# A third wait at each chunk's start: holding GpSimd's gathers until the gather ahead of the previous chunk's last has landed

**Trace summary.** The page is one execution under the profiler, slowest core; times in us unless marked ns, Lnnn a source line. Parts: engine busy times, 40 slices in busy tenths (PEclk is TensorE's granted clock), DMA queues, the critical chain, the costliest instruction groups (busy, mean ns, idle before and its releaser), DMA issues. The chain is left out here.

```text
span 3851.0 us, 51204 instructions
## 1 busy us (share of the span) xinstructions
PE 3057.6 (79%) x16304; PEld 2667.2 (69%) x16304; DVE 1182.7 (31%) x2874; ACT 400.5 (10%) x1010; POOL 2481.7 (64%) x2784
## 2 busy tenths in 40 slices
PE   4777777777878777887878878887888888888885
PEld 4666666666767666666666666766777777877775
DVE  5222222222223222222222222333433444443313
ACT  1000000000000000000000000000212122211332
POOL 5666666666666666666666666666666666666343
PEclk9777787777778777777777777666988899889998
DMA  7344344333334333333333333333555555555775
GB/s 184 121 122 121 120 134 124 120 121 120 122 119 138 97 95 94 96 97 94 96 93 97 95 94 114 94 95 115 178 162 179 190 190 185 171 175 183 247 257 195
DMA packets 276975, 524.33 MB, mean 136 GB/s; under 512 B 60783, under 2 KB 180331, under 8 KB 276716
## 3 DMA queue, kind: packets, MB, share of 16 engines
q0 software_dynamic: 121152, 331.40, 28.6%
q1 hardware_dynamic: 154396, 190.17, 15.4%
q10 hardware_dynamic: 1296, 1.24, 0.1%
HBM read 458.71 MB, written 63.91 MB: 136 GB/s over the span
## 5 line engine op out<-in xcount | busy, mean ns | idle before, releaser
L703 POOL DMA_INDIRECT arena<-rows_dram,arena x2396 | 2284.0, 953 | 1145.5 <-issue 620.6
L1888 PE MATMUL bank<-arena 128*128 128x128 f32 x4836 | 1205.5, 358 | 679.0 <-DMA arena<-rows_dram,arena 628.0
L1888 PEld LDWEIGHTS bank<-arena 128*128 128x128 f32 x4836 | 932.5, 241 | 926.5 <-DMA arena<-rows_dram,arena 632.2
L1487 DVE TENSOR_TENSOR arena<-arena,bank 128x256 f32 x807 | 338.9, 420 | 2215.7 <-PE bank L1892 2167.6
L1892 PE MATMUL bank<-arena 128*128 128x128 f32 x4836 | 869.8, 329 | 2.7 <-issue 2.7
L1892 PEld LDWEIGHTS bank<-arena 128*128 128x128 f32 x4836 | 800.3, 244 | 1.3 <-issue 0.7
L1748 PE MATMUL bank<-arena 128*128 128x256 f32 x2400 | 605.8, 393 | 3.1 <-DVE zcol L1502 2.9
L1748 PEld LDWEIGHTS bank<-arena 128*128 128x128 f32 x2400 | 447.8, 199 | 52.8 <-issue 3.7
L1406 DVE TENSOR_TENSOR arena<-bank,arena 128x1408 f32<-128x1408 f32 x222 | 355.4, 1603 | 9.9 <-issue 9.9
L1802 PE MATMUL bank<-arena 128*128 128x128 f32 x1152 | 150.1, 287 | 0.0
L1802 PEld LDWEIGHTS bank<-arena 128*128 128x128 f32 x1152 | 147.0, 205 | 1.0
(11 more groups left out here) (227 smaller groups left out, 1504.5 us busy)
## 6 DMA issues: line engine op xcount, KB each, us to landing
arena<-in_L_ffn_W_dram SPq DMA_DIRECT2D x112, 512.0 KB, 4.5
arena<-in_L_ffn_W_dram SPq DMA_DIRECT2D x44, 1024.0 KB, 7.0
arena<-rows_dram,arena POOLq DMA_INDIRECT x2418, 2.8
xs_dram<-zslot SPq DMA_DIRECT2D x25, 1224.0 KB, 5.9
arena<-xs_dram SPq DMA_DIRECT2D x56, 136.0 KB, 3.0
rows_dram<-arena SPq DMA_DIRECT2D x50, 128.0 KB, 1.8
arena<-in_L_gnn_weights_dram SPq DMA_DIRECT2D x6, 1024.0 KB, 11.1
arena<-ys_dram SPq DMA_DIRECT2D x8, 640.0 KB, 7.9
```

Of the source, the lines that this page charges most:

```text
L703: nc.gpsimd.indirect_dma_start(out=gath[:, slot, :], out_offset=None, in_=rows_dram[l], in_offset=bass.IndirectOffsetOnAxis(ap=idx_ring[:, ...
L1487: nc.vector.tensor_tensor(acc, acc, edge_sum(l, q).rearrange("p (k r n) -> p k r n", k=KD, r=REL), ALU.add).then_inc(S["tile_add"], 1)
L1888: nc.tensor.matmul(edge_sum(l, q)[:, 0:WC], gath[:, slot, 0:P], onehot[:, slot, :], start=first, stop=last)
```

**Timings so far.**

| | us |
|---|---|
| median of 3 runs | 3854.17 |
| lowest, highest | 3854.04, 3858.75 |
| the profiled execution's own time | 3853.08 |
| its span in the profile | 3851.0 |

**Computes.**

```python
def _rgcn_layer(x, W, root, bias, src, dst, seg):
    agg = jax.ops.segment_sum(x[src], seg, num_segments=N_REL * N_NODES)
    agg = agg.reshape(N_REL, N_NODES, -1)
    return jnp.einsum('rnd,rde->ne', agg, W) + x @ root + bias
...
h = x
for l in range(N_LAYERS - 1):
    h = jax.nn.relu(_rgcn_layer(h, weights[l], roots[l], biases[l], src, dst, seg))
h = jax.nn.sigmoid(_rgcn_layer(h, weights[-1], roots[-1], biases[-1], src, dst, seg))
```

**Modification.** Between the copy of the row numbers and the wait for that copy, GpSimd gets one more wait: for the landing of the gather that was issued last but one before this chunk, that is slot 9 of the previous chunk's slots 0 to 10 (`CH` is 11, `SLOTS_G` 33). The first chunk of a layer has none. Nothing else changes.

```diff
                             if l > 0 and is_first(s) and a == 1:
 
                                 wait(pool, "last_st", 16 * l)
+                            if a > 0:
+                                wait(pool, s_gath[CH * a - 2], gathered(l, CH * a - 2, s.m))
+                            elif not is_first(s):
+                                wait(pool, s_gath[SLOTS_G - 2], gathered(l, SLOTS_G - 2, s.m - 1))
                             wait(pool, "ix_ready", CHUNKS * l + CPS * s.m + a + 1)
                             pool.nop(nofuse=True)
                             for j in range(n):
```

**After the run.** Slower: a run takes 2.2% more time than it did.

| | before | after |
|---|---|---|
| median, us | 3854.45 | 3941.06 |
| lowest, highest, us | 3850.6, 3866.53 | 3937.77, 3948.42 |
| the profiled execution's own time, us | 3853.08 | 3933.31 |
| its span, us | 3851.0 | 3930.4 |

The change makes the kernel slower by 86.6 us; the ratio after to before is 1.0224, with a 95% interval of 1.021 to 1.0238. The profiled executions are not among those of the first two rows.

What follows compares the result with a forecast made beforehand. GpSimd's pace, a gather every 1.25 us, was taken to bound the kernel until 3600 us. 3854 + 67 for usual chunk starts + 43 for late landings = 3964 us, range 3895 to 4025.

Steps and rivals of the forecast that it cites:

- GpSimd sets the pace, so what it loses is lost: Until 3600 us: GpSimd practically never waits for TensorE, so what it loses at a chunk's end lengthens the walk.
- The mid-chunk wait as a measure of the new one: At some 217 chunk starts: 3.47 us start to start, as in mid-chunk, makes each 0.31 us later, 67 us.
- Late landings: At chunk starts: the new wait meets late landings, 104 us at full rate, of which 43 us was taken.
- The two reasons to take less than half of the late landings' full rate: A load one wait sits out isn't met by the next; TensorE may not need every gather at once: 43, not 104.
- The way to the other side: Fewer gathers in flight land sooner, mid-chunk waits shrink, the copy hides the new wait: about 3780 us; faster by over 0.2%: 0.06.

**Why the prediction was right, and where its sum was off.**

The cause of the slowdown is that GpSimd, whose stream of gathers sets the pace, is held at nearly every chunk's start until a gather lands that was issued only 3.2 us before the start would have come without the new wait. Its idle time ahead of chunks' first gathers grew by 105.3 us, 18.5 us of that came back in the wait in mid-chunk, and the last gather starts 80.5 us later; the profiled span grew by 79.4 us and the median by 86.6 us, to 3941.06. That it is the landing, and not the added instruction, was shown by asking for a gather four slots older with as many instructions: 3857.37 us beside 3858.25 us of the kernel before. Asking for one slot younger, the last gather of all, took 4219.54 us.

The prediction put the cost at 110 us: 67 us for the usual start and 43 us for late landings. Two errors went opposite ways. The usual loss at a start came to about 82 us, and late landings to about 5 us once what came back is taken off, so the forecast lies within range in part by luck.

Point by point:

- **GpSimd sets the pace, so what it loses is lost.** Right. It was read from GpSimd's waits for TensorE, 0.6 us in 900. With the wait put on the last slot, 285.6 us more in the start of the last gather stood against 287.7 us more idle time ahead of gathers; with the older mid-chunk wait taken out of the kernel before, it took 3547.26 us, 303 us less. In either direction it goes one to one.
- **The mid-chunk wait as a measure of the new one: 0.31 us for each start, 67 us.** The way of reading was right, the size a little low. The forecast took 3.47 us from a gather's start to the start of the one released by its landing, in mid-chunk; at the chunk's start it is usually 3.55 to 3.60 us. The distance that was already there is 3.16 to 3.18 us, as forecast. So the usual start lost 0.41 us and not 0.31. 20 of the 220 starts lost next to nothing; the other 200 come to 82 us. The instruction by itself costs nothing measurable when its gather has long landed. What makes up the other 0.1 us is open: behind the new wait GpSimd still passes the wait for the copy ahead of the gather, but no run takes that apart.
- **Late landings: another 43 us.** This step failed, and by its mechanism. It took the mid-chunk wait's mean in the last layer (2.52 us) as a rate at which any wait meets late landings. The mean itself was too high: the stretch from 2700 us leaves out the layer's first 370 us, and over the whole layer it is 162.4 us in 73 waits, 2.22 us. Above all, late landings have a place. In the last layer most fall in the first chunk of a span, whose mid-chunk wait before the change is 3.07 us on average, against 1.47 in the second and 2.10 in the third. Its start is shielded: two scatters stand between the slot that the new wait asks for and the start, and 18 of 25 such starts are as short as before. All 25 together lost 3.7 us. So idle time ahead of first gathers grew by 31.0 us in the last layer, no more than in layers 0 and 1 (40.8 and 33.5), where fewer landings are late. Over all layers late landings made 23 us (105.3 less 82), and 18.5 us came back in mid-chunk, some 5 us in place of 43. With the scatters moved ahead of the third chunk these starts waited 2.56 us instead of 0.97, and the kernel took 3978.23 us in one execution; that run also shifted the loads of weights, so it shows the shielding but not its exact worth.
- **The two reasons to take less than half of the late landings' full rate (104 us).** The one held: a load that one wait sits out is not met by the next. The mid-chunk wait gave back 18.5 us. Third chunks of layer 0 show it: the start went from 0.75 to 1.64 us, the mid-chunk wait from 1.59 to 1.36. The other, that TensorE may not need every gather at once, was wrong: TensorE took up nothing. The shielded starts were in neither reason.
- **The way to the other side: fewer gathers in flight land sooner, 3780 us.** It didn't come: the kernel took 3941 us. The median landing is 2.8 us before, after, and with no wait for landings at all. By GpSimd's own pace, a gather every 1.25 us, only some two were in flight to begin with (an estimate from the two numbers).

Here is the changed kernel's timeline at a first chunk in the last layer, SyncE's issues and then GpSimd:

```profile
3017.79 0.84 SPq L555 DMA_DIRECT2D arena<-in_L_ffn_W_dram  x2
3020.63 0.38 SPq L557 DMA_DIRECT2D arena<-in_L_ffn_W_dram  x1
```

```profile
3014.53 0.99 POOL L715 DMA_INDIRECT xs_dram<-arena  x1 [0.31 <-issue]
3015.53 0.20 POOL L734 COPY arena<-arena 128x11 int32 x1
3016.54 1.00 POOL L703 DMA_INDIRECT arena<-rows_dram,arena  x1 [0.82 <-POOL arena L734]
...
3021.62 0.95 POOL L703 DMA_INDIRECT arena<-rows_dram,arena  x1 [0.30 <-issue]
3027.56 0.94 POOL L703 DMA_INDIRECT arena<-rows_dram,arena  x1 [4.99 <-DMA arena<-rows_dram,arena]
```

The chunk's start is released by the copy, so the new wait costs nothing here; the expert weights, issued at 3017.79 and 3020.63, are under way when the mid-chunk wait asks for a gather, and it is held 4.99 us. The same place seven spans earlier has the scatters ahead and no loads beside it:

```profile
2645.49 0.99 POOL L715 DMA_INDIRECT xs_dram<-arena  x1 [0.30 <-issue]
...
2654.81 0.94 POOL L703 DMA_INDIRECT arena<-rows_dram,arena  x1 [1.30 <-DMA arena<-rows_dram,arena]
```

It is so throughout the last layer. In its first seven spans no weights are loaded, and the first chunk's mid-chunk wait is 1.25 to 1.37 us, also in the four that have scatters ahead. In each of the other 18 spans weights are loaded around the gather that is waited for, and the wait is 2.91 to 5.22 us. So the scatters don't make the landings late, and the loads fit in every span; that the loads are the cause rests on this match, since no run left them out.

**What to carry to other kernels.**

A wait for a landing in the stream of the engine that sets the pace is priced by start to start: take the distance from a gather's start to whatever an existing wait lets go, and compare it with the distance already there. Then look at where late landings fall and what already stands ahead of each wait, chunk by chunk: a mean over a stage says neither. And price the waits that are there as well: here the older one cost 303 us of 3850 and the new one beside it 87 us, while the landings were as quick without either. Such prices don't add up singly: the new wait alone, without the older one, cost 141 us, since it then met the late landings that the older one had sat out. The Trainium skill, in "DMA: Bandwidth & Descriptors" (section "Rules for kernel authors"), advises issuing a DMA early and waiting on its semaphore late; the runs agree: the same wait, asked for a gather four slots older, was free.

**What the runs showed of the hardware.**

- The waits don't change how fast a gather of 128 rows lands here: the median is 2.7 to 2.8 us with one wait for each chunk of 11, 2.8 us with two, and 2.8 us with none. More than some two gathers in flight at a time (an estimate from 2.8 us and 1.25 us) were tried by no run.
- Gathers land later beside large transfers of another queue: after 4.6 us instead of 2.8 in a stretch in which 1224 KB moved. The Trainium skill says in "DMA: Bandwidth & Descriptors" (section "Queues, rings and completion order") that each DMA engine takes turns between its queues packet by packet. The delay agrees with sharing of that kind, but no run here separates it from other causes.
